# Sixty-four first-layer matmuls placed between the heads of an attention stage, and a layer-norm prologue placed one quarter later

## The edit

In every block but the first, the first four W1 slabs of the feed-forward block (slabs 0 to 3 of quarter 0) are multiplied during attention, one matmul of 512 columns behind the value product of each of the 64 steps. Their results are gathered in the PSUM tile `ps_oB`, which was the second of the two tiles of the value product; the value product now has `ps_oA` alone. Every sixteenth step ScalarE puts a Gelu on the gathered tile and writes it to `kvlatT`, from which quarter 0 reads its first four slabs. Quarter 0 then computes slabs 4 to 15. The three W1 loads that come first are queued ahead of attention. The layer norm prologue for the next block, now a function, is issued behind quarter 0 in place of ahead of it, in all blocks but the last; its load of `xside`, which shares memory with `kvlatT`, waits for the end of quarter 0's W2 product where the first part is on.

```diff
--- before.py
+++ after.py
@@ -380,6 +380,8 @@
     ln_V_done = 0
     acc_base_S = None
     ln_carry = None
+    xin_side_next = None
+    g1_prev = [None]
     proj_last_T = 0
     kv_written_V = 0
 
@@ -648,6 +650,12 @@
         per_V = p.c["s_V"]
         kv_written_V = p.c["s_V"]
 
+        ins_on = m > 0
+        w1q_slot = {}
+        if ins_on:
+            for b3 in range(3):
+                w1q_slot[b3] = ring_load(R_w1, w1_t[b3], cast_at["w1"][0])
+
         NIT = NSUB * H
         st_T = [0] * NIT
         ma_V = [0] * NIT
@@ -746,31 +754,50 @@
 
         def emit_av(i):
             s, h = it_sh(i)
-            par = i % 2
             p.wait("tensor", "s_S", pe_S[i])
-            if i >= 2:
-                p.waitt("tensor", ao_V[i - 2])
+            if i >= 1:
+                p.waitt("tensor", ao_V[i - 1])
             else:
-                p.waitt("tensor", ao_free[par])
+                p.waitt("tensor", ao_free[0])
                 p.wait("tensor", "s_S", gate_S)
-            p.do("tensor", lambda e, s=s, h=h, par=par: e.matmul(
-                ps_o2[par][:, 0:128], vbuf[:, s, h * 128:(h + 1) * 128],
-                pT_sb[par][:, 0:128], start=True, stop=False))
-            p.do("tensor", lambda e, s=s, h=h, par=par: e.matmul(
-                ps_o2[par][:, 0:128], vbuf[:, s + 1, h * 128:(h + 1) * 128],
-                pT_sb[par][:, 128:256], start=False, stop=False))
-            p.do("tensor", lambda e, s=s, h=h, par=par: e.matmul(
-                ps_o2[par][:, 0:128], vper[:, h * 128:(h + 1) * 128],
-                pT_sb[par][0:16, 256:384], start=False, stop=True), inc="s_T")
+            p.do("tensor", lambda e, s=s, h=h: e.matmul(
+                ps_o2[0][:, 0:128], vbuf[:, s, h * 128:(h + 1) * 128],
+                pT_sb[i % 2][:, 0:128], start=True, stop=False))
+            p.do("tensor", lambda e, s=s, h=h: e.matmul(
+                ps_o2[0][:, 0:128], vbuf[:, s + 1, h * 128:(h + 1) * 128],
+                pT_sb[i % 2][:, 128:256], start=False, stop=False))
+            p.do("tensor", lambda e, s=s, h=h: e.matmul(
+                ps_o2[0][:, 0:128], vper[:, h * 128:(h + 1) * 128],
+                pT_sb[i % 2][0:16, 256:384], start=False, stop=True), inc="s_T")
+            if ins_on:
+                b, kk = i // 16, i % 16
+                jj = w1q_slot[b]
+                if kk == 0:
+                    p.waitt("tensor", R_w1.loaded[jj])
+                    if g1_prev[0] is not None:
+                        p.wait("tensor", "s_S", g1_prev[0])
+                p.do("tensor", lambda e, jj=jj, kk=kk: e.matmul(
+                    ps_o2[1][:], R_w1.bufs[jj][:, kk, :], xnT[:, kk, :],
+                    start=(kk == 0), stop=(kk == 15)), inc="s_T")
+                if kk == 15:
+                    R_w1.free[jj] = ("s_T", p.c["s_T"])
+                    if b < 1:
+                        w1q_slot[b + 3] = ring_load(R_w1, w1_t[b + 3],
+                                                    cast_at["w1"][0])
             av_T[i] = p.c["s_T"]
 
         def emit_ao(i):
             s, h = it_sh(i)
-            par = i % 2
             p.wait("scalar", "s_T", av_T[i])
-            p.do("scalar", lambda e, s=s, h=h, par=par: e.copy(
-                aoT[:, h, s * 128:(s + 1) * 128], ps_o2[par][:, 0:128]),
+            p.do("scalar", lambda e, s=s, h=h: e.copy(
+                aoT[:, h, s * 128:(s + 1) * 128], ps_o2[0][:, 0:128]),
                 inc="s_S")
+            if ins_on and i % 16 == 15:
+                b = i // 16
+                p.do("scalar", lambda e, b=b: e.activation(
+                    out=kvlatT[:, b, :], in_=ps_o2[1][:],
+                    func=AF.Gelu_apprx_tanh, bias=b1T[:, b:b + 1]), inc="s_S")
+                g1_prev[0] = p.c["s_S"]
             ao_V[i] = ("s_S", p.c["s_S"])
 
         for j in range(4):
@@ -793,7 +820,7 @@
         core_last_T = p.c["s_T"]
         core_last_S = p.c["s_S"]
         tr_free = [("s_S", pe_S[NIT - 2]), ("s_S", pe_S[NIT - 1])]
-        ao_free = [ao_V[NIT - 2], ao_V[NIT - 1]]
+        ao_free = [ao_V[NIT - 1], ao_V[NIT - 1]]
         for j in range(4):
             ev_ring.free[j] = ("s_S", ex_S[NIT - 4 + j])
 
@@ -829,12 +856,15 @@
                         ALU.mult, ALU.add))
         proj_sub_V = [p.c["s_V"]] * NSUB
 
-        if m + 1 < nmega:
+        def emit_xside_prerun():
+            nonlocal xin_side_next, ln_carry
             nb = (m + 1) // MPB
             nrow = ((m + 1) % MPB) * MEGA
             p.wait("scalar", "s_V", xside_consumed_V)
             p.wait("scalar", "s_S", core_last_S)
             p.wait("scalar", "s_T", core_last_T)
+            if ins_on:
+                p.wait("scalar", "s_T", pass2_T)
             p.dma("scalar", xside[:], x_d[nb, nrow:nrow + 128, :], "xs")
             xin_side_next = ("xs", p.c["xs"])
 
@@ -892,7 +922,8 @@
         acc_final_V = [0] * NSUB
         pass2_T = 0
         for q in range(4):
-            for j in range(16):
+            jstart = 4 if (q == 0 and ins_on) else 0
+            for j in range(jstart, 16):
                 jq = q * 16 + j
                 jj = ring_load(R_w1, w1_t[jq], cast_at["w1"][q])
                 bk = ev_next()
@@ -905,9 +936,9 @@
                 g_T = p.c["s_T"]
                 R_w1.free[jj] = ("s_T", g_T)
                 p.wait("scalar", "s_T", g_T)
-                if j == 0 and q > 0:
+                if j == jstart and q > 0:
                     p.wait("scalar", "s_T", pass2_T)
-                if j == 0 and q == 0:
+                if j == jstart and q == 0:
                     p.wait("scalar", "s_T", core_last_T)
                     p.waitt("scalar", lnT_done)
                 p.do("scalar", lambda e, j=j, jq=jq, bk=bk: e.activation(
@@ -924,12 +955,15 @@
                     if sl == 0 and s == 0:
                         p.wait("tensor", "s_S", hq_S)
                     for c in range(16):
-                        p.do("tensor", lambda e, jj=jj, c=c, s=s, bk=bk: e.matmul(
-                            ev_ring.bufs[bk][:, 0:256],
-                            hT[:, c, s * 128:(s + 1) * 128],
-                            R_w2.bufs[jj][:, c, :],
-                            start=(c == 0), stop=(c == 15)),
-                            inc=("s_T" if c == 15 else None))
+                        hsrc = kvlatT if (q == 0 and ins_on and c < 4) else hT
+                        p.do("tensor",
+                             lambda e, jj=jj, c=c, s=s, bk=bk, hsrc=hsrc:
+                             e.matmul(
+                                 ev_ring.bufs[bk][:, 0:256],
+                                 hsrc[:, c, s * 128:(s + 1) * 128],
+                                 R_w2.bufs[jj][:, c, :],
+                                 start=(c == 0), stop=(c == 15)),
+                             inc=("s_T" if c == 15 else None))
                     g_T = p.c["s_T"]
                     p.wait("vector", "s_T", g_T)
                     if q == 0 and sl == 0:
@@ -945,6 +979,8 @@
                         acc_final_V[s] = p.c["s_V"]
                 R_w2.free[jj] = ("s_T", p.c["s_T"])
             pass2_T = p.c["s_T"]
+            if q == 0 and m + 1 < nmega:
+                emit_xside_prerun()
         gcol_read_V = p.c["s_V"]
         hT_last_reader_T = p.c["s_T"]
         xnT_last_reader_T = p.c["s_T"]
```

## The computation

```python
xn = _layernorm(x, axis=-1)
x = x + _L0_attn_ref(xn, Wq, Wkv, Wk, Wv, Wo) + _L0_ffn_ref(xn, router_weight, router_bias, w1, b1, w2, b2)

# attention: 16 heads of 128, latent of 512
q = (x @ Wq).reshape(B, S, H, hd)
kv_latent = x @ Wkv
k = (kv_latent @ Wk).reshape(B, S, H, hd)
v = (kv_latent @ Wv).reshape(B, S, H, hd)
mask = (ki <= qi) & ((qi - ki < WINDOW) | (ki < PERSIST))     # 128 and 16
attn = softmax(where(mask, q @ k * scale, min))
out = (attn @ v).reshape(B, S, D) @ Wo

# feed-forward, 8192 wide
h = gelu(xn @ w1 + b1)                 # tanh form
processed = h @ w2 + b2
out = xn + processed * sigmoid(xn @ router_weight + router_bias)
```

## Baseline

| what | value |
|---|---|
| time before, median of 2 runs | 7552.39 us (7457.91 to 7646.86) |
| the profiled execution's own time | 7185.25 us |
| its span, slowest core (core 3) | 7183.7 us |
| spans of the eight cores | 7128.0 to 7183.7 us |
| TensorE busy | 5874.1 us, 82% |
| VectorE busy | 1950.3 us, 27% |
| ScalarE busy | 1105.5 us, 15% |
| mean granted TensorE clock of core 3 | 0.860 of full speed |
| DMA, mean | 123 GB/s |
| L901, the W1 matmuls into three tiles | 933.8, 479.4 and 476.2 us busy |
| L927, the W2 matmuls into three tiles | 963.6, 495.2 and 495.0 us busy |

### Its profile

The page is one execution under the profiler, slowest core; times in us unless marked ns, Lnnn a source line. Parts: engine busy times, 40 slices in busy tenths (PEclk is TensorE's granted clock), DMA queues, the critical chain, the costliest instruction groups (busy, mean ns, idle before and its releaser), DMA issues.

```text
span 7183.7 us, 105106 instructions; the slowest of 8 cores (7128.0 to 7183.7 us)
## 1 busy us (share of the span) xinstructions
PE 5874.1 (82%) x37961; PEld 3609.8 (50%) x37961; DVE 1950.3 (27%) x4774; ACT 1105.5 (15%) x2727; POOL 158.8 (2%) x155
## 2 busy tenths in 40 slices
PE   2447666668997899968997899978997799977999
PEld 1124434435574356634674357634665357644666
DVE  2034000035112531136112431136212441136111
ACT  1012000004101220004101220104101130104100
POOL 2101010000000000000000000000000000000000
PEclk8757878886998789986998889986998879986988
DMA  9999999731443234431443234431443224431433
GB/s 115 112 114 114 153 146 138 154 116 64 141 150 138 75 112 150 153 117 55 144 156 132 89 99 148 152 126 52 145 160 135 88 91 148 150 132 44 150 138 135
DMA packets 449714, 885.87 MB, mean 123 GB/s; under 512 B 202880, under 2 KB 305856, under 8 KB 400064
## 3 DMA queue, kind: packets, MB, share of 16 engines
q1 hardware_dynamic: 152864, 587.61, 24.5%
q0 software_dynamic: 268704, 90.20, 14.5%
q10 hardware_dynamic: 27648, 201.34, 8.0%
HBM read 935.69 MB, written 123.73 MB: 147 GB/s over the span
## 4 chain that ended last, share of the span: by engine, by line
PE 58%; issue 20%; DVE 10%; DMA 8%; POOL 2%; ACT 1%; DVEq 1%; SPq 0%; ACTq 0%; POOLq 0%
PE ps_ev L927 11%; PE ps_ev L901 11%; PE ps_sA L927 5%; PE ps_sB L927 5%; PE ps_sB L901 5%; PE ps_sA L901 5%; PE ps_ev L809 3%; DVE negmax L695 2%; DMA wq_s<-wq_t 2%; PE ps_ev L584 2%; POOL w_t L85 1%; DMA wk_s<-wk_t 1%; DVE p_sb L718 1%; PE ps_sB L809 1%; PE ps_sA L809 1%
## 5 line engine op out<-in xcount | busy, mean ns | idle before, releaser
L927 PE MATMUL ps_ev<-w_s,hT 128*128 128x256 bf16 x8192 | 963.6, 277 | 151.4 <-DMA w_s<-w_t 122.1
L901 PE MATMUL ps_ev<-xnT,w_s 128*128 128x512 bf16 x4096 | 933.8, 387 | 93.3 <-DMA w_s<-w_t 69.5
L938 DVE SCALAR_TENSOR_TENSOR acc<-ps_ev,gcol,acc 128x256 f32<-128x256 f32 x512 | 247.9, 484 | 2703.3 <-PE ps_ev L927 2703.3
L927 PEld LDWEIGHTS ps_ev<-w_s,hT 128*128 128x128 bf16 x8192 | 810.0, 99 | 281.4 <-issue 175.9
L901 PEld LDWEIGHTS ps_ev<-xnT,w_s 128*128 128x128 bf16 x4096 | 406.3, 99 | 594.4 <-issue 159.8
L913 ACT ACTIVATE hT<-ps_ev,b1T 128x512 bf16<-128x512 f32 x256 | 175.2, 687 | 2258.7 <-PE ps_ev L901 2258.6
L901 PE MATMUL ps_sB<-xnT,w_s 128*128 128x512 bf16 x2048 | 479.4, 389 | 45.7 <-DMA w_s<-w_t 45.7
L901 PE MATMUL ps_sA<-xnT,w_s 128*128 128x512 bf16 x2048 | 476.2, 387 | 30.3 <-DMA w_s<-w_t 30.3
L927 PE MATMUL ps_sB<-w_s,hT 128*128 128x256 bf16 x4096 | 495.2, 275 | 0.0
L927 PE MATMUL ps_sA<-w_s,hT 128*128 128x256 bf16 x4096 | 495.0, 275 | 0.0
L927 PEld LDWEIGHTS ps_sB<-w_s,hT 128*128 128x128 bf16 x4096 | 403.7, 99 | 49.5
(11 more groups left out here) (190 smaller groups left out, 5825.4 us busy)
## 6 DMA issues: line engine op xcount, KB each, us to landing
w_s<-w_t SPq DMA_DIRECT2D x512, 512.0 KB, 3.5
w_s<-w_t SPq DMA_DIRECT2D x128, 1024.0 KB, 5.7
w_s<-w_t ACTq DMA_DIRECT2D x128, 1024.0 KB, 5.7
wq_s<-wq_t SPq DMA_DIRECT2D x128, 512.0 KB, 3.6
wo_s<-wo_t SPq DMA_DIRECT2D x64, 1024.0 KB, 5.6
w_t<-w POOLq DMA_DIRECT2D x64, 512.0 KB, 42.5
w_t<-w POOLq DMA_DIRECT2D x32, 1024.0 KB, 57.2
y<-acc ACTq DMA_DIRECT2D x32, 1024.0 KB, 5.4
```

The source lines that it names most:

```text
L901: p.do("tensor", lambda e, jj=jj, c=c, bk=bk: e.matmul(ev_ring.bufs[bk][:], R_w1.bufs[jj][:, c, :], xnT[:, c, :], start=(c == 0), stop=(c ...
L927: p.do("tensor", lambda e, jj=jj, c=c, s=s, bk=bk: e.matmul(ev_ring.bufs[bk][:, 0:256], hT[:, c, s * 128:(s + 1) * 128], R_w2.bufs[jj][:, ...
L938: lambda e, sl=sl, s=s, bk=bk: e.scalar_tensor_tensor(acc[:, s, sl * 256:(sl + 1) * 256], ev_ring.bufs[bk][:, 0:256], gcol[:, s:s + 1], ac ...
```

## A guess before measuring

It took TensorE to bound the feed-forward block and VectorE's 1.76 us turn attention. Terms -17.7 + 7.7 + 8 gave -2 us a block, -14 us in seven; between that and -80 us it chose -50 us: 7500 us, range 7340 to 7620.

## Measured

The edit saved 0.67% of the run time.

| what | before | after |
|---|---|---|
| median time | 7177.95 us (10 runs, lowest 7163.14) | 7130.23 us (11 runs, lowest 7112.01) |
| ratio of the comparable runs | | 0.9933, 95% interval 0.9917 to 0.9950 |
| span of the profiled execution, slowest core | 7183.7 us | 7119.9 us |
| ScalarE busy | 1105.5 us | 1209.3 us |
| mean granted TensorE clock, slowest core | 0.860 | 0.859 |

The change is a small gain, about 48 us. In some executions of either kernel the time is some per cent longer, with a lower granted clock on the cores of one die or of both; every ratio here leaves these runs out, among them the two of before that were known when the prediction was made (7457.91 and 7646.86 us). The median over all ten runs of before is 7177.95 us.

The account below looks back on a forecast made before the run.

Parts of the forecast that it names:

- The base: Whole kernel: the time before the change, from runs that spread widely, from which 50 us was taken to predict 7500 us.
- within 2%: Whole kernel: the changed time stays within 2% of the time before, chance 0.75.
- Four slabs, 13.8 us a block.: Feed-forward, quarter 0: four W1 slabs of 3.45 us each taken out, saving 13.8 us a block.
- The prologue's wait of 3.9 us, mostly saved.: Feed-forward: TensorE's 3.9 us wait for ScalarE's first Gelu, mostly saved with the prologue behind quarter 0.
- A turn grows by about 0.12 us, 7.7 us a block.: Attention loop: a 0.43 us matmul at half clock meets 0.31 us idle, adding 0.12 us a turn, 7.7 us a block.
- Each Gelu costs 2 us of the chain, 8 us a block.: Attention: each Gelu with table loads takes 3.3 us of ScalarE, 2 us reaching VectorE's chain; 8 us a block for four.
- If the denser matmuls bring the full clock, -80 us: Attention: full TensorE clock returns, the 7.7 us vanish and Wo starts warm, about -80 us in all; four chances in ten.
- The sum: Whole kernel: -17.7 + 7.7 + 8 = -2 us a block, -14 us in seven; likeliest case put at -50 us.
- The slow side, +125 us by a turn longer by the whole 0.43 us: Attention: clock stays 0.50, turn grows 0.43 us, 27.5 us a block, plus 8 for tables against 17.7 saved; 7677 us.

## Looking back

### Why the prediction missed its range and had the size of the gain

The main cause of the gain: TensorE had room in attention for 64 more matmuls, which took 13.8 us out of the feed-forward stage of every block but the first and stretched no turn of the attention loop (VectorE, which sets it, takes 1.76 us a turn before and after). The layer-norm prologue, issued one quarter later, no longer stalls TensorE, which is worth 5.8 us in each of six blocks. Attention gave 10.0 us a block back, 7.6 us of it by table loads of ScalarE. That makes 9.6 us a block in blocks 1 to 6, and 48 us in the measured times.

- **The base, the step that failed.** The prediction put 7500 us, some 50 us under the 7552.39 us of two runs, with a range of 7340 to 7620 us. The time was 7130.23 us against 7177.95 us, a difference of 48 us. The prediction took the median of 7457.91 and 7646.86 us as what the kernel before needs. The profiled execution of before, 7185.25 us, stood in the table beside them and lies below the whole range; six of the eight runs taken later agree with it (7163 to 7179 us). From it the same forecast would have given 7135 us. The forecast "within 2%" held at 0.9933.
- **"Four slabs, 13.8 us a block."** Right. Block 7, where no prologue is involved, shows it nearly alone: 56.3 us to 42.8 us, and 42.5 us with the insertion alone.
- **"The prologue's wait of 3.9 us, mostly saved."** Right in kind, sized too small: with the prologue moved alone the first layer of quarter 0 fell from 62.1 to 56.3 us, 5.8 us. Its reason was right too: before, VectorE had 9.72 us of long adds ahead of the prologue's statistics, and the first Gelu came 16.9 us after TensorE began the quarter, as against 11.6 us in the new place. Behind the wait TensorE's next 32 matmuls had taken 8.58 us where 7.07 us is usual, with a granted clock of 0.82 over them, so 1.5 us more were paid in clock. With the insertion alone the 3.89 us wait stood there again.
- **"A turn grows by about 0.12 us, 7.7 us a block."** Wrong: it did not grow. The sum compared the matmul's 0.43 us with an idle time of 0.31 us. But that idle time is counted from the modelled end of the 16-column matmul ahead, which is given 0.22 us although a new matmul can start 0.07 us behind it. Counted from start to start, the last scores matmul stood 0.53 us ahead of the transposes before (2500.28 to 2500.81) and 0.07 us after (2530.96 to 2531.03): 0.46 us of room, and the new matmul takes 0.40 us of it (2530.34 to 2530.74).
- **"Each Gelu costs 2 us of the chain, 8 us a block."** Right for the Gelus: each of the three inside the loop made one turn of VectorE 2.07 us longer, and the fourth, behind the last turn, kept the first Wo matmul back by 2.0 us, 8.2 us together. With Identity in Gelu's place, so without the loads, attention took 119.8 us instead of 127.4 us, and the loop lost nothing. The prediction had no term for the other 1.8 us: behind the last turn, where VectorE has no more work, the inserted matmuls and the single value tile drew the last value products apart. Which of the two did it is open. The Gelus' part does not hang on when the value tile is released: with that tile released before the Gelu, attention still took 127.4 us.
- **"If the denser matmuls bring the full clock, -80 us", at four chances in ten.** It did not happen: the clock stayed at 0.50 with TensorE busy 22.5 of 25 us. And it could not have paid so, as the 7.7 us that it was to save were never lost. With each inserted matmul issued twice the full clock did come, and the plain turn was again 1.76 us.
- **The sum.** The terms gave -2 us a block, and -50 us came out only by leaning towards the faster clock. The blocks 1 to 6 show -9.6 us. The difference is 7.7 us for the turn that did not grow and 1.9 us more from the prologue, less 1.8 us for the end of attention and 0.2 us more for the Gelus. That the forecast gain of 50 us met the measured 48 us was luck: the terms alone gave 14 us, and the rest was to come from a clock that did not rise.
- **The slow side, +125 us by a turn longer by the whole 0.43 us**, fell with the turn that stayed at 1.76 us.

### What to carry to other kernels

Room on a pipelined engine is read from start to start of its instructions, not from the idle time that a profile prints: here 0.46 us and not 0.31 us. Work that fits into it is free as long as another engine sets the turn, even if the first engine then looks full. Before work is moved between another stage's operations, count the table switches of ScalarE that it brings: table loads around four Gelus gave back 7.6 of the 13.8 us that the matmuls had won. Look also at the end of such a loop, where the engine that set the turn has no more work: there an added operation is no longer hidden (2.0 us for the last Gelu and 1.8 us for what stood ahead of it). A wait named in a trace is only where the engine stood: free it, and see whether the stage gets shorter, as here it did not. And where the few times of a kernel lie 4% apart, as 7185.25 and 7457.91 us do, the range of a forecast has to hold the change from either.

### What the runs showed of the hardware

In attention TensorE's granted clock was 0.50 with one inserted matmul of 512 columns a turn and TensorE busy 22.5 of 25 us. In the kernel that issues each of these matmuls twice it was 1.00 between the Gelus, with TensorE busy 16.0 of 20 us; at each Gelu, where TensorE waited for ScalarE, it fell back to 0.50, and one to five turns of 2.17 us later it was 1.00 again. The second 64 matmuls in a block's attention, each 0.43 us long at the half clock, so cost 128.5 - 127.4 = 1.1 us and not 27.5 us. On ScalarE a Gelu between Exps brought two table loads of 1.28 us each, and Identity in its place none.
